# Alternating the row strips of the score products in a linear-attention stage

### Which function is being tuned?

```python
q = (elu(q) + 1.0 + FEAT_EPS) / sqrt(E)
k = elu(k) + 1.0 + FEAT_EPS
kv_cumsum = cumsum(einsum('blhe,blhf->blhef', k, v), axis=1)
k_cumsum  = cumsum(k, axis=1)
num = einsum('blhe,blhef->blhf', q, kv_cumsum)
den = einsum('blhe,blhe->blh', q, k_cumsum)[..., None] + FEAT_EPS
out = (num / den).reshape(B, L, D) @ Wout.T + bout
```

### Which lines change?

Before, the four products of one strip were issued one after the other into one bank, and then those of the next strip into the other bank. Now both banks are taken first, and the products alternate between the two strips and their banks; each bank is signalled at its own last product.

```diff
                         elif r in (10, 11):
                             pe.wait_ge(s["emptied"], qk1_items[0])
 
-                            for a in ((0, 1) if r == 10 else (2, 3)):
-                                ps = dbank()
-                                at = slice(a * PAD, a * PAD + DH)
-                                for g in range(NG):
+                            pair = (0, 1) if r == 10 else (2, 3)
+                            banks = [dbank() for a in pair]
+                            for g in range(NG):
+                                for a, ps in zip(pair, banks):
+                                    at = slice(a * PAD, a * PAD + DH)
                                     last = nc.tensor.matmul(ps[:, g * P:(g + 1) * P], kT1[at, g, :], qT1[at, g, :], start=True, stop=True)
-                                last.then_inc(s["dfilled"], 1)
+                                    if g == NG - 1:
+                                        last.then_inc(s["dfilled"], 1)
                             att_item[0] = ditems[0]
```

### What did one profiled run look like?

One profiled execution on the slowest core, in us unless ns is written; L12 is line 12 of the kernel. 1 busy time (PEld: TensorE's weight loads), 2 busy tenths in 40 slices (PEclk: granted clock), 3 DMA queues, 4 the chain that ended last, 5 costly groups with the idle time before them and its releaser, 6 DMA issues. The chain is left out here.

```text
span 4147.8 us, 72696 instructions
## 1 busy us (share of the span) xinstructions
PE 3176.8 (77%) x23504; PEld 2501.4 (60%) x23504; DVE 3166.2 (76%) x8248; ACT 2606.4 (63%) x5852; POOL 1758.7 (42%) x4119
## 2 busy tenths in 40 slices
PE   2478887777767778887777888778876688877787
PEld 1356666566656666665655666656664566666666
DVE  5677889996468888989347788899925878899961
ACT  0566678765466667777346677677735667776751
POOL 2654444432455444343245544443324544544320
PEclk8567778767777777777767787777876687887787
DMA  3000000000000000000000000000000000000000
GB/s 112 1 1 4 4 4 4 1 3 5 4 4 2 4 4 4 4 3 1 6 4 4 4 4 2 4 4 3 3 7 4 1 4 4 4 3 2 3 3 3
DMA packets 23933, 25.07 MB, mean 6 GB/s; under 512 B 6278, under 2 KB 22679, under 8 KB 23450
## 3 DMA queue, kind: packets, MB, share of 16 engines
q1 hardware_dynamic: 13198, 12.11, 1.0%
q10 hardware_dynamic: 10252, 7.39, 0.6%
HBM read 15.30 MB, written 4.19 MB: 5 GB/s over the span
## 5 line engine op out<-in xcount | busy, mean ns | idle before, releaser
L940 ACT ACTIVATE signs<-scores,limit 128x384 bf16<-128x384 f32 (+7 forms) x1024 | 792.2, 774 | 162.9 <-POOL limit L1088 83.6
L1087 POOL TENSOR_SCALAR limit<-sums,step_size,next_limit 128x1 f32<-128x1 f32 x512 | 200.9, 392 | 1476.9 <-ACT signs L940 1475.4
L1266 DVE MAX8 tops<-rest 128x8 f32<-128x384 f32 (+7 forms) x1024 | 779.6, 761 | 36.4 <-DVE rest L1259 1.2
L948 ACT ACTIVATE probs<-ring 128x512 f32<-128x512 f32 (+3 forms) x768 | 376.2, 490 | 383.5 <-PE ring L699 354.6
L698 PE MATMUL ring<-qT,kT 128*128 128x128 bf16 x2304 | 411.1, 256 | 148.0 <-ACT oT L897 88.9
L940 ACT ACTIVATE signs<-scores,first_limit 128x512 bf16<-128x512 f32 (+7 forms) x512 | 396.8, 775 | 107.1 <-ACT probs L948 95.8
L1259 DVE SCALAR_TENSOR_TENSOR rest<-scores,limit 128x512 f32<-128x512 f32 (+7 forms) x512 | 420.6, 822 | 12.8 <-DVE X L1350 2.0
L1221 DVE TENSOR_SCALAR_CACHE_REDUCE scores<-sring 128x512 f32<-128x512 f32 (+3 forms) x768 | 399.6, 543 | 36.1 <-PE sring L672 35.3
L699 PE MATMUL ring<-identb,drop 128*128 128x128 bf16 x2304 | 411.0, 256 | 0.0
L698 PEld LDWEIGHTS ring<-qT,kT 128*128 128x128 bf16 x2304 | 272.4, 119 | 213.7 <-issue 146.2
L819 PE MATMUL ring<-xgT,w 128*128 128x128 f32 x2048 | 383.6, 312 | 2.8 <-ACT unsentT L897 2.6
(11 more groups left out here) (194 smaller groups left out, 7407.5 us busy)
## 6 DMA issues: line engine op xcount, KB each, us to landing
w<-in_W ACTq DMA_DIRECT2D x2, 2048.0 KB, 11.2
X<-in_x SPq DMA_DIRECT2D x32, 128.0 KB, 2.1
out<-X SPq DMA_DIRECT2D x32, 128.0 KB, 1.7
down_rows<-in_W_con ACTq DMA_DIRECT2D x1, 1024.0 KB, 6.1
up_rows<-in_W_expT SPq DMA_DIRECT2D x1, 1024.0 KB, 11.5
w_qkv<-in_WqkvT SPq DMA_DIRECT2D x1, 768.0 KB
down_tree<-in_down_tree ACTq DMA_DIRECT2D x1, 512.0 KB
up_tree<-in_up_tree SPq DMA_DIRECT2D x1, 512.0 KB
```

The source lines that it names most:

```text
L940: nc.scalar.activation(signs[:, 0:width], scores[:, n % NS, 0:width], ACT.Sign, bias=at, scale=-1.0, accum_out=sums[:, n % NR, j:j + 1]).t ...
L948: nc.scalar.activation(probs[:, ex[0] % NP, 0:cw], ps[:, 0:cw], ACT.Exp, scale=1.0 / SCALE)\
L1266: nc.vector.max(tops[:, i:i + 8], left).then_inc(s["dve_step"], 1)
```

### How fast was the old version?

| | |
|---|---|
| time, median of 3 | 4149.97 us (4148.07 to 4153.09) |
| the profiled execution: time, span | 4149.56 us, 4147.8 us |
| TensorE matmul busy | 3176.8 us (77%) |
| VectorE busy | 3166.2 us (76%) |
| ScalarE busy | 2606.4 us (63%) |
| GpSimd busy | 1758.7 us (42%) |
| mean granted TensorE clock | 0.755 of full speed |
| the products in question (L783) on TensorE | 1024 records, 206.4 us |
| their masking on VectorE (L1329) | 128 instructions, 86.8 us |

### What did the forecast say?

TensorE and VectorE were taken to hold each other up through the two dring banks; 58 to 104 us behind the fetch, about half taken back, gave +30 to +55 us and 4183 us, range 4140 to 4225.

### Faster or slower?

The kernel now needs 0.71% more time.

| | before | after |
|---|---|---|
| time, median | 4149.02 us | 4177.72 us (4175.85 to 4178.31) |
| ratio | | 1.0071, 95% interval 1.0059 to 1.0083 |
| profiled execution: time, span | 4149.56, 4147.8 us | 4178.31, 4176.6 us |
| TensorE matmul busy | 3176.8 us | 3077.3 us |
| VectorE busy | 3166.2 us | 3160.9 us |

The kernel became 0.7% slower, 28.7 us, while TensorE's matmul busy time fell by 99.5 us. The far count is the single number per slot that `count_far` puts into `dring`. A granted clock of 1.00 is TensorE's full clock (2.4 GHz), 0.50 the half clock (1.2 GHz).

The account below looks back on a forecast made before the run.

Parts of the forecast that it names:

- That the first strip would move behind the fetch: At the dring banks, taking both first moves the first group, 1.15 us at full clock, behind the far count's fetch.
- That loads go one after another and little is gained: In the products, weight loads run serially, so 58 to 104 us of TensorE work come behind the fetch.
- The sum: At products and masks, 58 to 104 us behind the fetch, about half taken back: +30 to +55 us.
- one mask per pair: At the masks, full overlap would leave one mask, 0.69 us, after the products: at most 35 us in 50 pairs.
- The strongest case for faster: In the products, strips and loads overlap fully, TensorE loses half of 206 us, VectorE waits less: about 4135 us; faster 0.18.

### Why the direction was right, the step in between wrong, and the size luck

**The main cause of the outcome.** Alternating needs both PSUM banks at once, and one of the two still held the far count, a single number per slot that TensorE puts into the same two banks and that VectorE fetches only at its next slot (all engines step through a common list of slots, 16 to a tile). So the first strip's products, which had run in the shadow of that wait, moved behind the fetch, and TensorE's wait in front of the products grew from 56.0 to 158.4 us. The alternating strips then took no longer than one strip alone, 2.08 against 2.07 us at half clock, so TensorE was done about as soon after the fetch as before; but both banks came full at the end of that time, and the first bank's mask, which used to run while the second bank was filled, now stood in VectorE's path. At the pair that was compared, the last mask ended 3.67 us after the fetch began and not 3.00; the difference is close to one mask of 0.69 us. VectorE's waits for the products grew from 45.3 to 79.1 us. The two slots with masks grew by 31.1 us in sum; 12.9 us came back in the slot behind them, and 11.6 us were added in the rest. With half of the first strip issued before the fetch, the mask found its bank early again, the masking slots gave back 30.4 of the 31.1 us, and the kernel took 4142.07 us; with all the products issued ahead of the count that holds the bank, it took 4125.42 us. The loss belongs to the place of the products behind the fetch, and not to alternating.

**That the first strip would move behind the fetch: right.** The prediction read this off the 50 waits of 1.1 us between the two groups of a pair and off the bank order, and the trace shows it.

**That loads go one after another and little is gained: wrong.** The step rested on an operation with 17 moving columns in which a record took 0.23 us, nearly all of it weight load, and took loads in two row strips to be serial as well. In the changed kernel 16 loads of two strips took 1.81 us where 8 of one strip took 1.77. The trace of the kernel before had no case of two row strips in alternation, and a row of another kind was put in its place. The Trainium skill, page "TensorE: Matmul & The Clock Gate", section "The mechanism", states that a weight load overlaps with running matmuls if its row group is another one; the 16 loads in 1.81 us agree.

**The sum: wrong terms, and a near result by luck.** The prediction put 58 to 104 us of TensorE's work behind the fetch, took half of it back as slack, came to +30 to +55 us and forecast 4183 us, 33 us above the time before. But as the strips overlapped, hardly any TensorE time was added behind the fetch. The measured 28.7 us lies just below that span, because another term, one mask per pair, came to a similar size. The prediction had that term too, as what full overlap would cost at most: 0.69 us in 50 pairs, 35 us. That estimate is the one that the trace bears out, at 31.1 us in the masking slots.

**The strongest case for faster, full overlap giving about 4135 us: its condition came true, its consequence did not.** It let TensorE lose half of its 206 us (it lost 89.3) and took VectorE's wait for the products to shrink with it; that wait grew. The products stood behind the fetch, and what they lost in busy time came back as waiting: busy and idle time of these products together were 280.7 us before and 293.1 us after. In a place where they are off the path, ahead of the far count, alternating saved 52.3 us of TensorE time, and the times were 4125.42 us with it and 4124.80 us without.

**The rest of the sum, and what stays open.** The slot behind the masks gave 12.9 us back out of waiting: VectorE came to it later, and its idle time, nearly all of it for TensorE's results, fell by 5.5 us in that slot and by 7.3 us in front of the fetch that ends it. The growth in the last two slots of a tile goes with slower expert products two to three slots earlier, at a lower clock. VectorE's wait in the last slot for the expert products of an older tile rose from 86.7 to 101.7 us, and the mean of those matmuls from 407 to 426 ns: 149 of the 1024 records took over 600 ns, 79 before, where most take 379. In tile 14 the 16 records of one stage took 5.41 us at a granted clock of 0.69, and before 3.72 us at 1.00. The eleven tiles in which such records are new there (5, 7, 12, 14, 15, 20 to 23, 29 and 30, counting all 32 from 0) are the ones in which the last two slots grew by over 0.5 us, and in the one tile where they went away (tile 6) those slots shrank. No run changed the clock alone, so this stays a reading of the traces. Why the clock falls in one tile and not in another stays open.

### What carries over to other kernels?

Before making an engine's work shorter, see what it waits for at its start: work that runs in the shadow of a wait may cost nothing, and a form that needs a second buffer earlier brings it out of the shadow. Two buffers that come full one after the other let the consumer work on the first while the second fills; two that came full together cost it nearly one mask per pair here (0.67 us), though both were filled in the time of one. Where a small item holds a buffer of a ring until a late consumer takes it, try issuing the large items ahead of it: that move alone was worth 0.6% here, with or without the alternation.

### What did the hardware show that was not expected?

Two row strips of 16 rows, f32, 128 weight columns and 128 moving columns, overlapped fully when they alternated: 16 records in 2.08 us at half clock and 1.16 us at full, as long as 8 records of one strip (2.07 and 1.15 us). One strip right behind the other overlapped in part already: 16 records took 3.09 us at half clock, not 4.14. So against back to back alternation is worth a factor of 1.5, and against two separate groups 2, in the time of the products. The Trainium skill, page "TensorE: Matmul & The Clock Gate", section "Measured speedup vs the span model", gives 3.07 for four row strips; no run here has four.

A change in one stage went with another clock in stages far from it. With both banks taken first and the strips one after another behind the fetch, a slot with expert products ran at a granted clock of 0.50 in six tiles where the changed kernel had 1.00; in the tile that was compared it took 10.90 us and not 7.20, more than the change cost in any pair of its own. What TensorE did just before hardly differs: in the slot ahead it was busy 6.68 of 8.00 us, at a clock of 0.87 on average, and in the changed kernel 6.58 of 7.90 us at 1.00. The kernel before has this too: in one tile the same slot took 11.02 us at 0.50, and in the changed kernel 7.18 us at 1.00.
